# A selective-scan and expert kernel: a fourth place for decays, in SBUF, and four moved ScalarE passes

## The edit

`fourth_decay` is a new SBUF tile of 128 x 512; the decay of unit t goes to PSUM bank t % 4 for t % 4 below 3, and to the new tile for t % 4 = 3. `AHEAD` goes from 2 to 3. A decay waits for the scan four units before it. In `PREP` (tiles 2 to 15) the softplus passes Abs/Relu and Exp of the third and fourth block go from units 33, 34, 40 and 41 to 35, 36, 41 and 42, a GpSimd-issued addition from 42 to 43, and the second block's convolution copy from 63 of the tile before to 62. Room for the tile comes from laying four 64-column tiles of the expert selection over the tile of zeros, with a wait for the store of the zeros in front of the selection.

```diff
-AHEAD = 2
+AHEAD = 3
...
-    keep_in=(-9, -3, 3, 9), act_xs=(-7, -1, 5, 11), silu_x=13,
+    keep_in=(-9, -3, 3, 9), act_xs=(-7, -2, 5, 11), silu_x=13,
...
-    pe_dt=((14, 15), (23, 24), (30, 31), (37, 38)), abs=(16, 26, 33, 40), exp=(17, 27, 34, 41),
+    pe_dt=((14, 15), (23, 24), (30, 31), (37, 38)), abs=(16, 26, 35, 41), exp=(17, 27, 36, 42),
...
-    ln=44, rest=((36, 37), (52, 53)), add_e=(30, 42), add_rest=(38, 54), add_ln=(44, 44), u=(48, 48, 60, 61),
+    ln=44, rest=((36, 37), (52, 53)), add_e=(30, 43), add_rest=(38, 54), add_ln=(44, 44), u=(48, 48, 60, 61),
...
-def decay_bank(t):
-
-    return 1 if t == UNITS - 1 else t % 3
-
-
-def bank_before(t):
-
-    if t == UNITS - 1:
-        return t - 2
-    return t - 3 if t >= 3 else (-4, -1, -2)[t]
...
-        sel.best = sb("best", [P, CAP])
-        sel.place = sb("place", [P, CAP], U32)
-        sel.placef = sb("placef", [P, CAP])
-        sel.token = sb("token", [P, CAP], U32)
+        sel.zeros = sb("zeros", [P, CW])
+        sel.best = sel.zeros[:, 0:CAP]
+        sel.place = sel.zeros[:, CAP:2 * CAP].bitcast(U32)
...
-        zeros = sb("zeros", [P, CW])
+        zeros = sel.zeros
+        fourth = sb("fourth_decay", [P, T])
...
+        def decay(t):
+
+            return fourth[:] if t % 4 == 3 else pa[:, t % 4, :]
...
-                    atleast(act, s_scan, UNITS * i + bank_before(t) + 1)
-                    act.activation(pa[:, decay_bank(t), :], rep[:, c % 2, t % 4, 0, :], ACT.Exp,
+                    atleast(act, s_scan, UNITS * i + t - 3)
+                    act.activation(decay(t), rep[:, c % 2, t % 4, 0, :], ACT.Exp,
...
-                    v.tensor_tensor_scan(h[:, quad % 4, t % 4, :], pa[:, decay_bank(t), :], bq[:, quad % 2, t % 4, :],
+                    v.tensor_tensor_scan(h[:, quad % 4, t % 4, :], decay(t), bq[:, quad % 2, t % 4, :],
...
+                            v.wait_ge(d_zero, 16 * (acc_dram.shape[0] // T))
```

More of the change, by code:

```diff
@@ L222, in sandwich @@
         sel.cand = sel.xnt[0:R, 0:width]
-        sel.best = sb("best", [P, CAP])
-        sel.place = sb("place", [P, CAP], U32)
-        sel.placef = sb("placef", [P, CAP])
-        sel.token = sb("token", [P, CAP], U32)
+        sel.zeros = sb("zeros", [P, CW])
+        sel.best = sel.zeros[:, 0:CAP]
+        sel.place = sel.zeros[:, CAP:2 * CAP].bitcast(U32)
+        sel.placef = sel.zeros[:, 2 * CAP:3 * CAP]
+        sel.token = sel.zeros[:, 3 * CAP:4 * CAP].bitcast(U32)
         sel.mass = sb("mass", [P, 1])
@@ L1147, in early @@
                         v.wait_ge(s_seg, 1)
-                        v.tensor_copy(sel.placef[:], sel.place[:]).then_inc(s_tok_step, 1)
+                        v.tensor_copy(sel.placef, sel.place).then_inc(s_tok_step, 1)
                         v.wait_ge(s_tok_step, 1)
-                        v.tensor_scalar(sel.token[:], sel.placef[:], sel.first_row[:], None, ALU.add).then_inc(s_tok, 1)
+                        v.tensor_scalar(sel.token, sel.placef, sel.first_row[:], None, ALU.add).then_inc(s_tok, 1)
                 def bulk_statistics(g):
```

## The program it belongs to

```python
dt = softplus(dt @ W_dt)                       # (B, L, 512)
A_disc = exp(A[None, None] * dt[..., None])    # the "decays": (B, L, 512, 16)
Bx = dt[..., None] * Bm[:, :, None, :] * xs[..., None]
def step(h, inp):
    Ad_t, Bx_t, C_t = inp
    h = Ad_t * h + Bx_t                        # the scan along the sequence
    y = einsum('bdn,bn->bd', h, C_t)
    return (h, y)
...
x = x + layernorm(attn(layernorm(x)))
x = x + layernorm(experts(layernorm(x)))       # top-64 tokens of each expert
```

## The kernel as it stood

| what | value |
|---|---|
| median of 3 runs | 2137.26 us (2135.37 to 2141.5) |
| the profiled execution's own time | 2135.28 us |
| its span in the trace | 2133.5 us |
| busy in the span: VectorE (DVE) | 1845.6 us, 87% |
| GpSimd (POOL) | 1807.7 us, 85% |
| TensorE (PE) | 1658.1 us, 78% |
| ScalarE (ACT) | 1388.6 us, 65% |
| first scan starts, last scan starts | 88.9 us, 1906.5 us |

### Its profile

One profiled execution on the slowest core, in us unless ns is written; L12 is line 12 of the kernel. 1 busy time (PEld: TensorE's weight loads), 2 busy tenths in 40 slices (PEclk: granted clock), 3 DMA queues, 4 the chain that ended last, 5 costly groups with the idle time before them and its releaser, 6 DMA issues. The chain is left out here.

```text
span 2133.5 us, 23092 instructions
## 1 busy us (share of the span) xinstructions
PE 1658.1 (78%) x5588; PEld 645.0 (30%) x5588; DVE 1845.6 (87%) x2055; ACT 1388.6 (65%) x2629; POOL 1807.7 (85%) x700
## 2 busy tenths in 40 slices
PE   7877979797888889787888897878788885552790
PEld 3322323232322323232323232323232231211790
DVE  6478999999999999999999999999999999998221
ACT  2565677778686868677877777777868685542121
POOL 4385999999999989898989999999999998960556
PEclk9888979898998989898989898989899895656895
DMA  6773366675666675747474756666566656328742
GB/s 231 162 196 85 94 145 158 140 163 132 157 145 148 143 165 115 183 111 174 111 174 115 160 135 148 150 140 163 129 157 143 142 140 158 89 71 295 235 86 64
DMA packets 202065, 312.12 MB, mean 146 GB/s; under 512 B 31680, under 2 KB 99010, under 8 KB 201952
## 3 DMA queue, kind: packets, MB, share of 16 engines
q1 hardware_dynamic: 181424, 247.65, 45.0%
q0 software_dynamic: 19888, 62.32, 14.9%
q10 hardware_dynamic: 640, 1.05, 0.2%
HBM read 85.24 MB, written 39.60 MB: 59 GB/s over the span
## 5 line engine op out<-in xcount | busy, mean ns | idle before, releaser
L1116 DVE TENSOR_TENSOR_SCAN room<-pa,carry,room 128x512 f32<-128x512 f32 x1024 | 1239.4, 1262 | 92.9 <-ACT pa L959 76.8
L1330 POOL TENSOR_TENSOR room<-room 128x2048 f32<-128x2048 f32 x256 | 1181.4, 4627 | 130.3 <-ACT carry L952 130.2
L959 ACT ACTIVATE pa<-room,neg_a 128x512 f32<-128x512 f32 x1024 | 696.5, 688 | 322.2 <-DVE room L1116 318.8
L589 PE MATMUL py<-room,blk 128*32 128x512 f32 x2048 | 343.6, 744 | 160.3 <-DVE gate L1122 94.0
L1102 DVE TENSOR_TENSOR room<-room,pb 128x2048 f32<-128x2048 f32 x176 | 397.7, 2260 | 0.0
L1323 POOL TENSOR_TENSOR room<-room,b_rep 128x2048 f32<-128x2048 f32 x80 | 365.7, 4571 | 7.0 <-DVE room L1116 5.0
L653 PE MATMUL pp<-xs,w_dtx 128*128 128x512 f32 x512 | 248.2, 619 | 14.9 <-DVE du L1042 7.1
L617 PE MATMUL pp<-xsp,w_conv 128*128 128x512 f32 x512 | 242.5, 607 | 6.2 <-ACT xsp L812 6.2
L609 PE MATMUL pp<-xnt,w_in 128*128 128x512 f32 x256 | 168.6, 795 | 79.8 <-ACT xs L819 62.0
L662 PE MATMUL pb<-bc,sel_b 32*128 32x512 f32 x256 | 180.0, 789 | 63.2 <-DVE room L1102 63.2
L589 PEld LDWEIGHTS py<-room,blk 128*32 128x32 f32 x2048 | 45.0, 118 | 358.8 <-issue 210.5
(11 more groups left out here) (190 smaller groups left out, 1796.4 us busy)
## 6 DMA issues: line engine op xcount, KB each, us to landing
room<-du SPq DMA_DIRECT2D x1016, 128.0 KB, 2.4
du<-du POOLq DMA_DIRECT2D x56, 512.0 KB, 5.9
room<-in_L_ffn_w_dram SPq DMA_DIRECT2D x39, 512.0 KB, 7.0
room<-bc_scratch SPq DMA_DIRECT2D x64, 256.0 KB, 4.9
du<-late POOLq DMA_DIRECT2D x28, 512.0 KB, 5.6
combine_scratch<-zeros SPq DMA_DIRECT2D x16, 520.0 KB, 10.4
xt<-in_L_attn_x_dram SPq DMA_DIRECT2D x16, 512.0 KB, 3.6
b_rep<-bc_scratch SPq DMA_DIRECT2D x64, 128.0 KB, 4.7
```

The source lines that it names most:

```text
L589: mm = pe.matmul(py[32 * j:32 * j + 32, :], blk[:], h[:, quad % 4, j, :], start=(g == 0), stop=(g == 3), tile_position=(0, 32 * j))
L959: act.activation(pa[:, decay_bank(t), :], rep[:, c % 2, t % 4, 0, :], ACT.Exp, scale=neg_a[:, a_column(t):a_column(t) + 1]).then_inc(s_exp, 1)
L1116: v.tensor_tensor_scan(h[:, quad % 4, t % 4, :], pa[:, decay_bank(t), :], bq[:, quad % 2, t % 4, :], carry[:, par, t:t + 1], ALU.mult, ALU ...
L1330: pool.tensor_tensor(h[:, quad % 4], h[:, quad % 4], c_rep[:, par, quad % 4, :].unsqueeze(1).broadcast_to((P, 4, T)), ALU.mult).then_inc(s ...
```

## Timing with the edit

Change in run time: +10.7%.

The kernel after takes 2366.79 us (median of 4 runs, 2365.89 to 2368.39) against 2137.36 us before: a ratio of 1.1071, 95% interval 1.1053 to 1.1088, 229 us slower.

The account below looks back on a forecast made before the run. VectorE and GpSimd in lockstep bound the kernel; GpSimd's standstill raises a tile from 112 to 126 us, 224 us over 16 tiles, to 2360; some 80 us more gave about 2430 us, range 2070 to 2510.

Parts of the forecast that it names:

- The cause: Every fourth scan, 256 of 1024: two SBUF inputs and GpSimd's SBUF products exclude each other; chance of slower 0.68.
- The floor: Scan stage: GpSimd stands still 16 x 1.262 = 20.2 us a tile, at least 126 us a tile, 2360 us overall.
- The term that was mis-sized: Ten quads where GpSimd also makes inputs: scans await products, carries release the next; 5 us a tile, 80 us in all.
- The strongest way to the other side: Scans and products run together undisturbed; longer lead wins some 50 of 76.8 us decay waits, about 2085 us; faster 0.28.

## Afterwards

### Why the prediction was right, and where a size was off

**The cause, shown.** The forecast was 2430 us, slower, because every fourth scan now reads both its streams from SBUF while GpSimd runs products that read SBUF, and the two exclude each other. The kernel took 2366.8 us, 1.107 times the time before. The 256 scans with the SBUF decay took 2542 ns instead of 1256 ns on average, 329 us together, and each one that was held, 172 of them, ended 1.07 to 1.10 us after a GpSimd product. With the fourth place alone, the lead and the ScalarE passes put back, the kernel took 2355.6 us. With the second stream of those scans taken from PSUM (their own inputs left out) they were back at 1255 ns and the kernel at 2138.7 us, although the SBUF decays were still written and read. With GpSimd's products with C cut to 8 of 512 columns the scans, both streams in SBUF as in the change, averaged 1418 ns. So it takes both: two SBUF inputs on VectorE, and a GpSimd product under way. The Trainium skill's page "SBUF — State Buffer", section "Who interferes with whom", says that a VectorE instruction with two SBUF inputs contends with a GpSimd instruction that reads SBUF. The section "Summary: rules for kernel authors" of the same page of the Trainium skill says that the second one to issue blocks until the first has finished. The trace agrees with both: the scan that started at 1135.49 us ended at 1139.71, 1.08 us after the product that was under way (it ended at 1138.63).

**The floor held, but another engine carried it.** The forecast let GpSimd stand still for 16 x 1.262 = 20.2 us a tile (one sixteenth of the sequence), 126 us at the least, or about 2360 us. The scan stage came to 2051.0 / 16 = 128.2 us a tile. But GpSimd mostly was not the one held: its product was already under way, and VectorE waited, 329 us in all. The 91 GpSimd products that started while a scan was held took some 0.92 us longer each, 84 us. VectorE's busy time a tile rose from 106.5 us by 16 x (2.542 - 1.256) = 20.6 to 127.1 us, and over the stage it was busy 2037.5 of 2051.0 us. GpSimd had 260 us of idle time in it, 134 of them under those scans. The forecast's 20.2 us are the scans' own length and the 20.6 us are VectorE's wait; no run shows that the two have to be alike, so that the floor came out so close is in part luck.

**The term that was mis-sized** is the one of 5 us a tile, 80 us in all, for scans that find a product under way and for carries that come late, on top of the floor. On top of 2360 us only 7 were left. The waits were there, 329 us on VectorE, but 90 of them took the place of idle time that VectorE had before, and the rest, some 240 us, stood in for the floor's 224 us instead of coming on top of them. The sum has a slip, too: 2360 + 80 is 2440 us, not the 2430 that were forecast.

**The strongest way to the other side had a wrong price.** It said that if both ran together undisturbed, the longer lead would win back 50 of the 76.8 us that the scans waited for decays, and end at 2085 us. With the exclusion taken away, by giving every fourth scan its second stream from PSUM, the kernel took 2138.7 us, no faster than before; one decay in four waited there for one scan more than in the change, so the lead was not quite the full one. The wait for the decays had fallen to 33.6 us, but the scans now waited 48.2 us for inputs that GpSimd makes: in the first ten quads (groups of four scans) of a tile GpSimd works without a gap, 13.45 us for each pair of quads. The trace before the change shows that pace already (13.44 us, again without a gap), so this limit could have been read before. The moved ScalarE passes alone, in the kernel before, won 12 us (2124.8 us): the waits for decays fell from 76.8 to 42.2 us, and a wait of 35.5 us for GpSimd's inputs, against 5.3 before, ate most of that.

**Open:** the longer lead and the moved passes cost 11 us in the presence of the fourth place (2366.8 against 2355.6 us). With them the scans that read both streams from SBUF average 2542 ns and without them 2477, 17 us in all, while the scans' idle time is 8 us less. Which of the two does it, and why the scans are held longer, no run shows.

### What to carry to other kernels

Before moving a VectorE operand from PSUM to SBUF for room, count the SBUF inputs of the instruction: with two of them it can be held by GpSimd's products that read SBUF, and here, beside a GpSimd that was busy 92% of the scan stage before, a scan of 1.26 us cost 2.54 on average. Look for such waits in the spread of an instruction's duration (1247 to 5581 ns here) and not in the idle column. And before paying for a longer lead, ask which engine will end the wait next: here it was GpSimd, at 13.45 us a pair of quads.

### What was not expected of the hardware

The hold is recorded as work. A held scan appears as an instruction of up to 5.58 us, so VectorE's busy share rose from 87% to 92% of the span while it did the same scans, and its idle time nearly vanished.

When a product ended, the scan that waited went ahead of the next GpSimd product in line. A pair of products, one right behind the other, took 9.91 us instead of 9.0 there: the first of them was held and took 5.44 us, against 4.50 us for the one behind it. No scan's time calls for more than one product: the longest took 5.58 us, against 1.25 + 4.53 = 5.78 us for a whole product and a scan.
